# Routed slots of a two-layer MoE kernel: half of the down projection as three float32r products, and another order of work at the ends of the stage

### What does this kernel compute?

```python
# cond layer: E=8, M=256, K=2, a shared expert of 512
logits = (x @ wt.T + repeat(g @ wg.T)) / 2
scores = softmax(logits); topk_w, topk_idx = top_k(scores, 2); topk_w /= topk_w.sum(-1)
gp  = leaky(einsum('th,ehm->etm', x, w_gate))
up  = einsum('th,ehm->etm', x, w_up)
y_all = einsum('etm,emh->eth', gp * up, w_down)      # [256] -> [512] for each expert
y = (y_all[topk_idx] * topk_w).sum(1)
y = y + leaky(x @ sw_gate) * (x @ sw_up) @ sw_down
# ffn layer: top 2 of 8 again, y = y @ We[e].T + be[e], weighted by a softmax of the two logits
out = x + ffn(y)
```

### What does the change do?

For each slot chunk 1 of the down projection stays plain float32, and chunk 0 becomes three float32r matmuls, of the hidden values' and the weights' high and low parts. The weights are split anew for each slot, into one buffer: ScalarE copies the high part (128x512), VectorE subtracts it (128x512); likewise for the turned hidden values (128x128 each). Both engines read the slot's expert into a register for that. At the front of the stage the rows of the first slots are split ahead of some gate and up weights, and SyncE loads the second half of `down_w`, between the last stores of the shared expert's result, instead of GpSimd at slot 16; experts 4 and 6 change places in the raw buffers. At its end the shared gate weight is loaded some slots earlier and split one step earlier. Semaphores that were used up earlier in the kernel serve for the new waits.

```diff
--- before.py
+++ after.py
@@ -172,7 +172,8 @@
         at(leak_end)
         hid = sb("hid", [P, M], F32)
         hid_T_at = cursor[0]
-        hid_T = sb("hid_T", [P, 2, MC, P], F32)
+        hid_T = sb("hid_T", [P, MC, P], F32)
+        hid_hl = sb("hid_hl", [P, 2, P], F32R)
         until(nc.sbuf_usable_end)
         at(leak_at)
         b_leak = sb("b_leak", [P, XB * P], F32)
@@ -252,9 +253,9 @@
             raw_at(e, big_at + e * W_EXPERT + W_EXPERT // 2)
         raw_at(3, down_at + 3 * W_EXPERT // 2)
         until(shared_at)
-        raw_at(6, down_at + W_EXPERT)
-        for e in (4, 5):
-            raw_at(e, shared_at + (e - 3) * W_EXPERT // 2)
+        raw_at(4, down_at + W_EXPERT)
+        for e in (5, 6):
+            raw_at(e, shared_at + (e - 4) * W_EXPERT // 2)
         until(work_at)
         at(shared_at)
         gather_ring = sb("gather_ring", [P, 2, GROUP, D], F32)
@@ -274,6 +275,9 @@
 
 
 
+        at(shared_at + 2 * KC * D * 4)
+        down_hl = sb("down_hl", [P, 2, D], F32R)
+        until(work_at)
         at(big_at)
         last_x = sb("last_x", [P, HALF, D], F32)
         until(big_at + LAST_DEAD * W_EXPERT)
@@ -385,6 +389,10 @@
         raw_loaded = {e: (x_loaded[e % 4], 16 * (XBLOCKS // XBUF) + 32 * (1 + e // 4)) for e in range(E - 1)}
         raw_loaded[7] = gu_loaded, 32
         slot_loaded = (small_in, 64), (x_loaded[3], 64)
+        down_late, DOWN_LATE = gu_loaded, 32
+        down_hi, DOWN_HI = iota_ready, 4
+        down_lo, DOWN_LO = iota_used, 4
+        hid_lo, HID_LO = small_copied, 1
         gu_hi = sem("gu_hi")
         gu_lo = sem("gu_lo")
         down_loaded = sem("down_loaded")
@@ -495,8 +503,6 @@
         HI_STEPS = {6: 0, 7: 7, 10: 1, 13: 2}
         LO_STEPS = {9: 0, 10: 7, 11: 1, 14: 2}
 
-        DOWN_AFTER = 16
-
         def splits_before(e):
             return SPLIT_ORDER.index(e)
 
@@ -609,6 +615,12 @@
                     sp.wait_ge(s_gu_done, 2 * KC * (b + 1))
                     load_raw(b)
                 for t in range(XB):
+                    if b == KEPT // XB - 1 and t % 2 == 0:
+                        n = 2 + t // 2
+                        sp.wait_ge(gu_lo, splits_before(6 - n) + 1)
+                        sp.dma_start(down_w[:, 2 * n:2 * n + 2, :, :].rearrange("p e k h -> p (e k) h"),
+                                     w_down[2 * n:2 * n + 2].rearrange("e (k p) h -> p (e k) h", p=P)
+                                     ).then_inc(down_late, 16)
                     store_p(b * XB + t, t % 2)
                 if b == 1:
                     sp.wait_ge(routed[0], 1)
@@ -642,9 +654,9 @@
             run(sp, slot_step, 4, last - last % 4, 4)
             for s in range(last - last % 4, last):
                 slot_step(s, s % 4)
+            load_shared([0])
             for s in range(last, NS - 3):
                 cond_step(s, s % 2)
-            load_shared([0])
 
             sp.wait_ge(turned[0], NS)
             for j in range(HALF, HALF + 2):
@@ -879,10 +891,6 @@
 
             for s in range(NS):
                 group = s // GROUP
-                if s == DOWN_AFTER:
-                    pool.wait_ge(gu_lo, GU_ALL)
-                    for n in range(2, DOWN_LOADS):
-                        load_down(n)
                 if s % GROUP == 0:
                     if group >= 2:
                         pool.wait_ge(x_stored[group % 2], 16 * (group // 2))
@@ -1140,6 +1148,7 @@
                 pe.wait_ge(hid_done, s + 1)
                 if not first:
                     pe.wait_ge(hidT_done, s)
+                    pe.wait_ge(hid_lo, HID_LO + s)
                 turn(ps_hT, hid, MC).then_inc(hid_turned, 1)
 
             def down(s, b, first=False):
@@ -1148,9 +1157,13 @@
                 pe.wait_ge(hidT_done, s + 1)
                 if not first:
                     pe.wait_ge(res_ready[0], s - 1)
-                for c in range(MC):
-                    ins = pe.matmul(ps_o[b], hid_T[:, 0, c, :], down_w[:, bass.ds(e, 1), c, :].rearrange("p a n -> p (a n)"),
-                                    start=c == 0, stop=c == MC - 1)
+                pe.matmul(ps_o[b], hid_T[:, 1, :], down_w[:, bass.ds(e, 1), 1, :].rearrange("p a n -> p (a n)"),
+                          start=True, stop=False)
+                pe.wait_ge(hid_lo, HID_LO + s + 1)
+                pe.wait_ge(down_hi, DOWN_HI + s + 1)
+                pe.wait_ge(down_lo, DOWN_LO + s + 1)
+                for n, (l, r) in enumerate(PASSES):
+                    ins = pe.matmul(ps_o[b], hid_hl[:, l, :], down_hl[:, r, :], start=False, stop=n == len(PASSES) - 1)
                 ins.then_inc(out_done[0], 1)
 
             def cond_step(s, b):
@@ -1169,7 +1182,8 @@
                     turn_hidden(s - 1, first=s == 1)
                 if s >= 2:
                     if s == 2:
-                        pe.wait_ge(down_loaded, 16 * DOWN_LOADS)
+                        pe.wait_ge(down_loaded, 32)
+                        pe.wait_ge(down_late, DOWN_LATE + 32)
                     down(s - 2, s % 2, first=True)
             run(pe, cond_step, 4, NS - 1, 2)
             for s in range(NS - 1, NS + 2):
@@ -1470,7 +1484,15 @@
                 act.wait_ge(hid_turned, s + 1)
                 if not first:
                     act.wait_ge(out_done[0], s)
-                copy(hid_T[:, 0, :, :].rearrange("p c n -> p (c n)"), ps_hT[:, 0:M]).then_inc(hidT_done, 1)
+                copy(hid_hl[:, 0, :], ps_hT[:, 0:P])
+                copy(hid_T[:, 1, :], ps_hT[:, P:M]).then_inc(hidT_done, 1)
+
+            def down_high(s, first=False):
+
+                e = act.value_load(expert[0][0:1, bass.ds(s, 1)], min_val=0, max_val=E - 1)
+                if not first:
+                    act.wait_ge(out_done[0], s)
+                copy(down_hl[:, 0, :], down_w[:, bass.ds(e, 1), 0, :].rearrange("p a n -> p (a n)")).then_inc(down_hi, 1)
 
             def result(s, b, first=False):
                 act.wait_ge(out_done[0], s + 1)
@@ -1482,15 +1504,16 @@
                 rows_hi(s + 1, 1 - b)
                 leak_slots(s, b)
                 hidden_T(s - 1)
+                down_high(s - 1)
                 result(s - 2, b)
 
 
 
             act.wait_ge(s_gu_done, 2 * UNITS)
             gu_high(3)
-            gu_high(5)
             act.wait_ge(s_p_done, HALF - XB + 1)
             rows_hi(0, 0, first=True)
+            gu_high(5)
             for j in range(HALF - XB, HALF - 1):
                 b_p_copy(j)
             act.wait_ge(s_p_done, HALF)
@@ -1505,23 +1528,29 @@
                     hidden_T(s - 1, first=s == 1)
                 if s == 1:
                     act.wait_ge(gu_lo, GU_ALL)
+                    act.wait_ge(down_loaded, 32)
+                    act.wait_ge(down_late, DOWN_LATE + 32)
+                    down_high(0, first=True)
                 if s >= 2:
                     act.wait_ge(p_stored[s % 2], all_turns(HALF, s % 2))
+                    down_high(s - 1)
                     result(s - 2, s % 2, first=True)
             run(act, cond_step, 4, NS - 1, 2)
             for s in range(NS - 1, NS + 2):
                 if s < NS:
                     leak_slots(s, s % 2)
-                if s == NS:
+                if s - 1 < NS:
+                    hidden_T(s - 1)
+                if s == NS - 1:
                     act.wait_ge(gu_done, NS)
                     split_shared(1, [0])
-                if s - 1 < NS:
-                    hidden_T(s - 1)
                 if s == NS:
                     s_rows_hi(HALF, 0)
                     load_x(HALF + 2, 0)
                 if s == NS + 1:
                     split_shared(1, [1])
+                if s < NS + 1:
+                    down_high(s - 1)
                 result(s - 2, s % 2)
 
 
@@ -1894,27 +1923,43 @@
                     dve.wait_ge(hid_turned, s)
                 tt(hid[:, :], leak[:, :], ps_gu[b][:, M:2 * M], ALU.mult).then_inc(hid_done, 1)
 
+            def down_expert(s):
+                return dve.value_load(expert[0][0:1, bass.ds(s, 1)], min_val=0, max_val=E - 1)
+
+            def down_low(s, e):
+
+                dve.wait_ge(hidT_done, s + 1)
+                tt(hid_hl[:, 1, :], ps_hT[:, 0:P], hid_hl[:, 0, :].bitcast(F32), ALU.subtract).then_inc(hid_lo, 1)
+                dve.wait_ge(down_hi, DOWN_HI + s + 1)
+                tt(down_hl[:, 1, :], down_w[:, bass.ds(e, 1), 0, :].rearrange("p a n -> p (a n)"),
+                   down_hl[:, 0, :].bitcast(F32), ALU.subtract).then_inc(down_lo, 1)
+
             def cond_step(s, b):
                 turn_rows(s + 1, 1 - b)
+                e = down_expert(s - 1)
                 rows_lo(0, s + 1, 1 - b)
                 hidden(s, b)
+                down_low(s - 1, e)
 
 
 
             turn_rows(0, 0, first=True)
+            rows_lo(0, 0, 0)
             gu_low(4)
+            turn_rows(1, 1)
             gu_low(3)
-            rows_lo(0, 0, 0)
-            turn_rows(1, 1)
+            rows_lo(0, 1, 1)
             gu_low(5)
-            rows_lo(0, 1, 1)
```

(5 more changed lines are left out.)

### What did one profiled run look like?

How to read it: one execution, slowest core, us unless ns; L and a number is a source line. 1 busy time by engine, 2 the same in 40 slices (tenths; PEclk the granted TensorE clock), 3 DMA queues, 4 the chain that set the end, 5 groups by cost and what they waited for, 6 DMA issues and landing times.

```text
span 1101.8 us, 18368 instructions
## 1 busy us (share of the span) xinstructions
PE 999.3 (91%) x4720; PEld 767.1 (70%) x4721; DVE 615.0 (56%) x1001; ACT 310.2 (28%) x588; POOL 336.2 (31%) x460
## 2 busy tenths in 40 slices
PE   7999999499999999999979999999899999999900
PEld 5778887366666666666658888888687887888700
DVE  5767645445555555555446554765565544666534
ACT  4412224233333333333342222332311111111100
POOL 0000023423333332000026531121333336767175
PEclk9999999689999999999999999999999999999955
DMA  8711256868787878333358884444754457999897
GB/s 314 257 42 39 77 191 209 266 209 269 233 254 235 249 237 256 110 110 107 110 200 288 268 253 142 135 135 123 232 170 144 147 169 244 322 320 312 266 287 241
DMA packets 144312, 225.10 MB, mean 204 GB/s; under 512 B 15225, under 2 KB 76153, under 8 KB 144137
## 3 DMA queue, kind: packets, MB, share of 16 engines
q1 hardware_dynamic: 113880, 125.38, 34.1%
q0 software_dynamic: 28368, 95.44, 28.7%
q10 hardware_dynamic: 2016, 3.67, 1.0%
HBM read 145.79 MB, written 78.64 MB: 204 GB/s over the span
## 4 chain that ended last, share of the span: by engine, by line
PE 78%; DMA 10%; POOL 5%; DVE 3%; issue 3%; ACT 1%; SPq 1%; ACTq 0%; POOLq 0%; DVEq 0%
PE ps_gu L1055 28%; PE ps_o L1055 22%; PE ps_o L1152 11%; DMA x_slots<-gather_ring 3%; POOL last_z L813 3%; PE ps_hT L973 2%; PE ps_gu L973 2%; PE ps_xT L973 2%; PE ps_yT L973 2%; POOL gather_ring L813 1%; PE ps_o L1002 1%; PE ps_r L1030 1%; PE ps_yT L1191 1%; PE ps_o L1103 1%; PE ps_r L1191 1%
## 5 line engine op out<-in xcount | busy, mean ns | idle before, releaser
L1055 PE MATMUL ps_gu<-gu_w,rows_T 128*128 x852 | 242.3, 434 | 7.1 <-DVE rows_T L1825 6.0
L1055 PE MATMUL ps_o<-ffn_w,rows_T 128*128 x936 | 237.3, 402 | 3.9 <-DVE rows_T L1825 2.6
L1055 PEld LDWEIGHTS ps_gu<-gu_w,rows_T 128*128 128x128 f32 x852 | 163.9, 193 | 74.7 <-issue 41.2
L1055 PEld LDWEIGHTS ps_o<-ffn_w,rows_T 128*128 128x128 f32 x936 | 170.5, 189 | 40.9 <-issue 5.5
L813 POOL DMA_INDIRECT gather_ring<-in_x,idx x71 | 72.3, 1018 | 285.9 <-DMA x_slots<-gather_ring 169.9
L1152 PE MATMUL ps_o<-down_w,hid_T 128*128 x284 | 137.4, 607 | 13.2 <-DMA down_w<-in_L_cond_w_down 12.4
L1825 DVE TENSOR_TENSOR rows_T<-ps_xT,rows_T 128x512 fp32r<-128x512 f32 x126 | 86.8, 689 | 87.9 <-ACT rows_T L1366 87.5
L1366 ACT ACTIVATE rows_T<-ps_xT 128x512 fp32r<-128x512 f32 x126 | 75.8, 602 | 115.2 <-PE ps_xT L973 103.1
L2010 DVE TENSOR_TENSOR res<-ps_o,bias 128x512 f32<-128x512 f32 x78 | 53.9, 691 | 90.3 <-PE ps_o L1055 74.6
L1055 PE MATMUL ps_gu<-sh_w,rows_T 128*128 128x512 f32 x384 | 98.9, 403 | 2.5 <-DVE sh_w L1650 1.9
L1055 PE MATMUL ps_gu<-x_T,sh_w 128*128 128x512 f32 x384 | 91.2, 391 | 0.0
(11 more groups left out here) (189 smaller groups left out, 1287.2 us busy)
## 6 DMA issues: line engine op xcount, KB each, us to landing
ffn_slots<-res SPq DMA_DIRECT2D x78, 256.0 KB, 2.5
rows<-x_slots SPq DMA_DIRECT2D x284, 64.0 KB
cond_slots<-res SPq DMA_DIRECT2D x71, 256.0 KB, 2.9
x_slots<-gather_ring POOLq DMA_DIRECT2D x35, 512.0 KB, 5.4
x_in<-in_x SPq DMA_DIRECT2D x8, 1024.0 KB, 7.7
we_raw<-in_L_ffn_We SPq DMA_DIRECT2D x32, 256.0 KB, 4.3
gu_raw<-in_L_cond_w_gate SPq DMA_DIRECT2D x8, 512.0 KB, 4.2
down_w<-in_L_cond_w_down POOLq DMA_DIRECT2D x4, 1024.0 KB, 9.7
```

The costliest lines, as they stand in the source:

```text
L1055: ins = pe.matmul(dst, lhs(l, c), rhs(r, c), start=n == 0, stop=n == len(steps) - 1)
```

### How long did it take before?

| | |
|---|---|
| median of 3 runs (lowest, highest) | 1103.94 us (1102.81, 1105.77) |
| time of the profiled execution, its span | 1103.5 us, 1101.8 us |
| busy share of the span: PE, PEld, DVE, ACT, POOL | 91%, 70%, 56%, 28%, 31% |
| PE matmuls of the down projection (L1152), busy, idle before them | 137.4 us, 13.2 us, of which 12.4 us behind the load of `down_w` |
| first and last of these matmuls start at | 222.3 us, 560.3 us |
| mean of one DVE transpose of 128x512 | 1108 ns |
| mean of one DVE operation on PSUM, 128x512 and 128x256 | 689 ns, 420 ns |
| mean of one ACT copy from PSUM, 128x512 and 128x256 | 602 ns, 385 ns |

### What was predicted before the run?

TensorE was taken to set the pace, with the ScalarE-VectorE chain nearly binding at a step of about 4.65 us. Gains of 5.5 us from steps and 10 from the front sum to 15.5, giving 1088.5 us, range 1079 to 1101.

### Did it help?

The kernel now needs 1.0% more time.

The changed kernel took 1115.4 us (median of 4 runs, 1115.05 to 1117.32) against 1103.38 us before (1101.36 to 1105.77): a ratio of 1.010, 95% interval 1.0078 to 1.0121. It is 1% slower. Its profiled execution has a span of 1113.6 us.

A forecast was written before the change was run, and what follows sets the result against it.

The forecast's parts named there:

- Three float32r products instead of one plain float32 chunk: Slots' down projection on TensorE: chunk 0 falls from 0.86 to 0.70 us, 11 us over 71 slots if nothing binds.
- The chain from ScalarE to VectorE and back: Each slot's split work takes 4.4 to 4.6 us against TensorE's 4.58; step about 4.65, only 5 to 6 us gained.
- The strongest way to slower: Expert reads stall ScalarE and VectorE 0.4 us per step; step 5.0 us, 19 us lost, 1113 us; slower 0.07.
- The front of the stage gives 10 us: Stage's start: down-weight load some 15 us earlier, against TensorE's 12.4 us wait and slow first down projection; 10 us net.
- The end gives nothing: Stage's end: one wait goes, but the last down projections wait longer; counted as zero.

The follow-up runs named there:

- the new order alone: Changed kernel with the down projection of before (both chunks plain float32, no splits), keeping its order at both stage ends: 1091.51 us, ratio 0.989.

### Why was the prediction wrong?

The prediction was 1088.5 us (1079 to 1101), faster; the kernel takes 1115.4 us against 1103.4 before. It gave this outcome a chance of 0.07.

**Main cause.** Each slot's step now holds a chain of ScalarE and VectorE work that is longer than TensorE's own work (5.06 us against 4.58), and a read of the slot's expert number into a register lies on it. With ScalarE's read taken out alone, the changed kernel goes from 1115.4 to 1093.6 us: that read, with the few register instructions behind it, turns a gain of 1% into a loss of 1%. It holds back ScalarE's copy of the weights, which needs the number, by 0.36 us as a rule and by up to 1.7 us in some steps, 30.4 us in all. Put another way, with the read left in and only VectorE's weight subtraction and its read moved behind the next transpose, so that the chain is shorter, the kernel takes 1101.1 us. The Trainium skill, "Advanced Engine Details and Errata", section "Sequencer and Instruction Queues", says that other engine instructions can be read and queued while a control instruction executes. The trace agrees for VectorE: its read, which stands behind the transpose in its order, is done by 495.23 us, while the subtraction of 494.6 us still runs, and the transpose, already issued, starts at 495.23 with no gap. ScalarE's copy needs the very number that is read, and there is a gap of 0.36 us before it.

Step by step:

- *Three float32r products instead of one plain float32 chunk save 0.16 us of TensorE's time in each slot.* Right. With the weights split for the first slot alone, the step is 4.59 us against 4.74, and the kernel takes 1083.0 us.
- *The chain from ScalarE to VectorE and back is 4.4 to 4.6 us, just about TensorE's new 4.58, and the step 4.65 us.* This is the step that failed. It lists each operation and its length nearly rightly (0.63 us for the copy of the weights, 0.69 for the subtraction), but gives the read nothing in the sum, and TensorE's restart behind a wait nothing either. Its terms add up to 4.35 us; the chain is 5.06 us. Of the difference 0.36 us is the read, between the copies of the hidden values and that of the weights, 0.38 the time from the last low part of the rows to TensorE's start, 0.13 the time between ScalarE's copy of the weights and VectorE's subtraction, and 0.1 the two copies of the hidden values (0.45 us for 0.35); against that ScalarE starts 0.02 us behind TensorE, and not 0.3. Steps of 4.6 and 5.3 us by turns came of it, for a TensorE that has stood is half a microsecond ahead in the round after, and longer ones: 5.03 us in the mean from the 4th to the 71st slot, for which 4.76 had been measured before. That is 17.9 us lost where 5.5 had been forecast as gained.
- *The strongest way to slower: the reads stall by 0.4 us in each step, the step becomes 5.0 us, 1113 us.* In the main that is what happened, with ScalarE's read alone in the chain: VectorE's runs beside its subtraction. That the 1113 comes so near to the 1115.4 is in part luck, for 17.9 us were lost and 5.7 gained, and not 19 and 10. The error was in the weight: the reads were only in this sentence, with a chance of 0.07 for slower, and not in the sum.
- *The front of the stage gives 10 us.* Mis-sized: 5.7 us in the changed kernel, 7.6 us with the new order alone. The two loads of the weights did move up, by 17 and 14 us, but two stores of 256 KB of the shared expert's result were issued right behind the first, and ScalarE stood 8.60 us until they had landed, where this store takes 2.2 us in the median before. TensorE stood 9.15 us for it, its granted clock fell to 0.50, and its next gate and up matmuls took 4.44 and 4.70 us, so that the low clock moved and did not go. The sum had no term for these stores. That the load held them up is read from their order and times, not shown by a run of its own; GpSimd issued a 512 KB store of gathered rows 0.35 us behind the first of them, and in the kernel before a store of the shared expert's result that was issued 0.9 us behind such a one took 4.85 us, so that it may have a part in it.
- *The end gives nothing.* So it came out (0.1 us), but as two terms that cancel. With the new order alone, the end of the stage is 4.3 us shorter; the splits for the last two slots, with no other work of TensorE to cover them, take it back.

The new order at both ends alone makes the kernel 1091.5 us, a gain of 12 us. So of the two halves of this change one is worth 12 us, and the other, as it is placed, costs 24.

It is not that VectorE or ScalarE had too much to do. With the subtraction behind the transpose and no read on ScalarE, all the splits of each slot are made, and in the last 100 us of the stage the step is 4.57 to 4.60 us. The whole kernel took 1093.1 us then, 10 us more than with the weights split once; in the traces about 6 of these lie in two long steps near the stage's front and in its end, and some 7 in disturbed steps up to 445 us, less 2 us elsewhere.

### What carries over to other kernels?

When work moves from the bottleneck engine to others, add up the chain that goes from one of its steps through the others to a later one, with everything that is issued on the way, register reads and restarts too; that the other engines are idle for half of the time is no proof. A value that is read from memory into a register belongs behind an instruction that runs long, as VectorE's read behind its 1.1 us transpose; moved to the head of its step it cost 17 us. A place ahead of a wait that is there anyway should do as well (ScalarE stands about 1 us in front of its first copy of the hidden values in every second step), but no run here tried it. And when a load is issued earlier on a queue, look for the small store that now stands behind it.

### What did the runs show of the hardware?

The time of a register read, and with it the wait in front of the instruction that needs the value, isn't constant. In the changed kernel, ScalarE's wait was 0.34 us in the mean and never over 0.37 us in the last 20 steps, behind GpSimd's last stores of gathered rows (SBUF to DRAM, 512 KB each), and 0.52 us in the mean and up to 1.72 in the 42 waits before that.

In the run with VectorE's read at the head of its step it is plainer, and the profile has the reads themselves. Of the 66 reads of ScalarE between 225 and 560 us (shortest, median and longest in ns):

```profile
L1492 ACTq TENSOR_LOAD <-expert x66: 273/279/1802, 226.3 to 558.2; - x66
```

The 12 that began 1 to 3 us after GpSimd had issued a store took 1.33 to 1.80 us each. The 26 that began 4 to 8 us after one took 0.27 to 0.30, and so did the 25 that began later than 6 us behind the last store, though rows were still loaded and results stored beside them. VectorE's reads in that run go the same way: the 12 that began 2 to 3 us after a store took 0.91 to 1.40 us, the 27 that began 4 to 9 us after one 0.30 to 0.32. In the changed kernel it is so for some reads only: of ScalarE's 15 that began 1 to 4 us after a store, the longest took 1.68 us and the shortest 0.28, and no other was over 0.29. An example from the timeline of the run with the read at the head, the store and then ScalarE's wait:

```profile
381.12 0.76 POOL L889 DMA_DIRECT2D x_slots<-gather_ring  x1
...
385.10 0.63 ACT L1380 ACTIVATE down_hl<-down_w 128x512 fp32r x1 [1.80 <-issue]
```

So it looks as if a sequencer's read of SBUF waits while such a store is being moved. That is read from the times at which they fall; a run without the stores, or with smaller ones, wasn't tried.
